# Three VectorE steps in the form with two full operands: normalization, finish and the first product of the combination

## The chip, the cores and the metric

The kernel runs on one core of one Trainium2 chip. Times are device microseconds of that core, from the runs of a program on the chip; where a profile is quoted, its times count from the start of the profiled span. PE in a profile is TensorE (PEld its weight loads), DVE is VectorE, ACT is ScalarE, POOL is GpSimd, SP is SyncE.

## What is computed

A transformer block in the macaron form over 4096 tokens (4 sequences of 1024) of width 128: a half-weighted mixture of experts, a linear attention, and the same mixture once more.

```python
x = L0_attn_x
x = x + 0.5 * _L0_ffn_ref(_layernorm(x), gate_w, expert_bias, w_up, w_down)
x = x + _L0_attn_ref(_layernorm(x), Wq, bq, Wk, bk, Wv, bv, Wo, bo)
x = x + 0.5 * _L0_ffn_ref(_layernorm(x), gate_w, expert_bias, w_up, w_down)
```

The parts of it that the change touches: `_layernorm` is `(x - mean) / sqrt(var + eps)` per token. `_L0_ffn_ref` takes the two best of 8 experts for each token, with weights w1 and w2 that sum to about 1, and computes `out = w1 * y1 + w2 * y2` from the two experts' results; then it normalizes `out` per token, adds its input (the normalized x), and the block adds half of that to x. The attention (16 heads of 64) uses relu features with cosine and sine weights and running sums of key times value.

## The kernel before

All of x lies in SBUF as `x_tok`, 32 tiles of 128 tokens by 128 features in fp32. Work on tokens goes by blocks of four tiles (512 tokens, `TPB = 4`), eight blocks in all; so each per-token step is a loop of four VectorE instructions on 128 x 128 elements. Every engine has its own program, written out in order by hand, and waits for the others on semaphores.

There are three stages. `ffn_*` with k = 0 runs the first mixture: tokens are scattered by GpSimd's indirect DMAs (`scatter`, L636) into rows sorted by expert, 2 x 23 pairs of 128-row tiles go through the up and down products, and the results are gathered back per token by GpSimd (`gather`, L665), two rows for each token. `attention_*` runs 64 steps (8 blocks of 512 tokens by 8 pairs of heads). Then `ffn_*` runs again with k = 1.

The steps that the change touches, all on VectorE:

- `combine` (L674) waits for a block's gathered rows and forms w1 * y1 into `zt` (L681, the first product; one instruction per tile, with w1 as a column of one value per partition), then adds w2 * y2 (L686), takes mean and variance (L691, L695) and var + eps (L698). GpSimd raises that to the power -1/2 (`finish_power`, L672).
- `finish_apply` (L700) subtracts the mean and multiplies by that power in `zt` (L705, the finish; two columns), and adds the block to x (L710).
- `ln_stats`, `ln_power` and `ln_apply` (L404 to L428) do the same for the layer norm ahead of the next stage: statistics (L407, L411, L414), the power on GpSimd (L419), and L426, the normalization, into `xn_new`, which TensorE then transposes.

Each of the three runs 16 times per kernel, four instructions each time: 192 instructions, 48 groups of four. Some of them run within the FFN stages: the first four blocks of each mixture are combined and finished in the second half of its own pairs (`ffn_dve`, L863 to L874), the last four of the second mixture at the very end (L876). The rest sits in the attention: `beside` (L1295) puts the combination of the first mixture's last four blocks and the normalizations for both neighbouring stages into certain steps of attention, always at the same place, behind the low part of the probabilities (L1274) and ahead of the key features (`k_features`, L1232), which end in what ScalarE and TensorE need for the next step.

GpSimd's work in an attention step is, in order: the low part of the features of q (L1376), the low parts of the running sums (L1379, L1380), and the cosine and sine products for the next q (L1358, twice), all TENSOR_TENSOR instructions with operands in SBUF; then extras of some steps, among them one gather or two scatters. `add_input` (L643) adds the normalized input of a mixture to x for 16 tiles in one instruction.

The gating steps of the third quarter (`gating`, L489) also lie beside attention steps. Some of them, as L527 and L533, have a second operand in which one value is repeated over the eight experts (`wide`, L507).

Of the kernel before, what the change touches and what calls it, by code (L numbers as in the profile page):

```python
# [20 lines left out]
P = 128  # L21
B, T, D = 4, 1024, 128
# [21 lines left out]
ALU = mybir.AluOpType  # L44
# [55 lines left out]
def build(nc, d):  # L100

    with ExitStack() as ctx:
# [7 lines left out]
        x_tok = sb("x_tok", [P, NTILE, D])  # L110
# [45 lines left out]
        w12 = sb("w12", [P, 2, NTILE])  # L156
# [159 lines left out]
        def tile_of(t3, n, t):  # L316

            return t3[:, bass.ds(n * TPB + t, 1), :].rearrange("p a d -> p (a d)")
# [102 lines left out]
        def ln_apply(v, r, n):  # L421

            v.wait_ge(ln_rstd, turn(r, n) + 1)
            v.wait_ge(ln_hi, turn(r, n) + 1)
            for t in range(TPB):
                i = nc.vector.tensor_scalar(xn_new[:, t, :], tile_of(x_tok, n, t), mv[:, t, 0:1], rstdh[:, t:t + 1],  # L426
                                            ALU.subtract, ALU.mult)
            i.then_inc(ln_norm, 1)  # L428

        def ln_transpose(pe, r, n):  # L430
# [215 lines left out]
        def rows_of(q):  # L646

            if EARLY <= q < NBLK:
                late = xhl[:, 1, :, :].rearrange("p (b t) f -> p b (t f)", b=2)[:, q % 2, :].bitcast(F32)
                return late.rearrange("p (t s f) -> p t s f", t=TPB, s=2)  # L650
            return yg[q % 2]
# [22 lines left out]
        def combine(v, q):  # L674

            tile0 = (q % 8) * TPB
            v.wait_ge(gath[q % 2], 16 * 2 * TPB * (q // 2 + 1))
            if q:
                v.wait_ge(f["fin_x"], q)
            for t in range(TPB):  # L680
                i = nc.vector.tensor_scalar(zt[:, t, :], rows_of(q)[:, t, 0, :], w12[:, 0, tile0 + t:tile0 + t + 1], None,  # L681
                                            ALU.mult)
            i.then_inc(f["comb_mul"], 1)
            v.wait_ge(f["comb_mul"], q + 1)
            for t in range(TPB):
                i = nc.vector.scalar_tensor_tensor(zt[:, t, :], rows_of(q)[:, t, 1, :], w12[:, 1, tile0 + t:tile0 + t + 1],  # L686
                                                   zt[:, t, :], ALU.mult, ALU.add)
            i.then_inc(f["comb_done"], 1)
            v.wait_ge(f["comb_done"], q + 1)
            for t in range(TPB):  # L690
                i = nc.vector.bn_stats(fst6[:, t, :], zt[:, t, :])  # L691
            i.then_inc(f["fin_st"], 1)
            v.wait_ge(f["fin_st"], q + 1)
            for t in range(TPB):
                i = nc.vector.bn_aggr(fmv[:, t, :], fst6[:, t, :])  # L695
            i.then_inc(f["fin_ag"], 1)
            v.wait_ge(f["fin_ag"], q + 1)
            nc.vector.tensor_scalar(fvar4[:], fmv[:, :, 1], LN_EPS, 4.0, ALU.add, ALU.mult).then_inc(f["fin_var"], 1)  # L698

        def finish_apply(v, q):  # L700

            tiles = slice((q % 8) * TPB, (q % 8 + 1) * TPB)
            v.wait_ge(f["fin_rstd"], q + 1)
            for t in range(TPB):
                i = nc.vector.tensor_scalar(zt[:, t, :], zt[:, t, :], fmv[:, t, 0:1], frstdh[:, t:t + 1],  # L705
                                            ALU.subtract, ALU.mult)
            i.then_inc(f["fin_z"], 1)
            v.wait_ge(f["fin_z"], q + 1)
            v.wait_ge(f["x_sum"], q // 4 + 1)
            nc.vector.tensor_tensor(x_tok[:, tiles, :], x_tok[:, tiles, :], zt[:], ALU.add).then_inc(f["fin_x"], 1)  # L710
# [967 lines left out]
```

## Time and profile before

| | |
|---|---|
| median of 3 runs | 1349.74 us (1349.39 to 1352.24) |
| the profiled execution's own time | 1352.92 us |
| its span | 1351.1 us |
| VectorE busy | 1007.1 us, 75% of the span |
| GpSimd busy | 755.3 us, 56% |
| ScalarE busy | 709.4 us, 53% |
| TensorE busy | 954.6 us, 71% |
| mean granted TensorE clock | 0.911 of full speed |

The profile is of one execution. Busy time is the time in which an engine had an instruction in work, and an instruction that has begun and is held by something counts as busy; so a long duration of a short instruction is a wait of a kind that the idle time doesn't show. Consecutive VectorE instructions overlap a little, as the next begins before the last has written its end. The chain of waits is followed back from the last instruction: at each step to what released it, or to the instruction before it on its engine.

### The profile page before, as it was taken

Reading aid. Unit: us, or ns where it says so; the run is one execution under the profiler, and the core shown is the slowest. Engines: PE = TensorE matmul, PEld = TensorE weight load, DVE = VectorE, ACT = ScalarE, POOL = GpSimd, SP = SyncE. Lnnn points to the kernel's source line nnn. Section 1 sums busy time; section 2 is a strip of 40 time slices with the busy share of each in tenths; the row PEclk is TensorE's granted clock in tenths of the full one; section 3 lists DMA queues with packets and bytes.
Section 4 is the critical chain, followed back from the end, with each engine's and each line's share of the span. In section 5 each row is a group of like instructions: output and inputs, shape, how many; then the busy total and the mean of one; then the engine's idle time right before and its main releaser. Section 6 shows DMA issues by size and latency. Waiting matters only on the chain.

```text
span 1351.1 us, 32918 instructions
## 1 busy us (share of the span) xinstructions
PE 954.6 (71%) x12872; PEld 756.6 (56%) x12872; DVE 1007.1 (75%) x2109; ACT 709.4 (53%) x1014; POOL 755.3 (56%) x635
## 2 busy tenths in 40 slices
PE   4203498787997797797878888878979585578810
PEld 3202388675776575575656666656657473457710
DVE  7884375697888889889899888888888673337834
ACT  2100376465775575665656676747757463346600
POOL 2277602552876676576666565558878506453354
PEclk9998699898998898998999999999999797689965
DMA  9312133330000000000000000000000122223231
GB/s 332 136 75 72 55 88 87 89 89 25 8 10 8 7 8 6 7 8 7 6 8 2 2 2 2 2 7 16 13 14 13 36 68 75 63 77 84 82 88 53
DMA packets 69508, 61.77 MB, mean 46 GB/s; under 512 B 8304, under 2 KB 60016, under 8 KB 69104
## 3 DMA queue, kind: packets, MB, share of 16 engines
q1 hardware_dynamic: 60448, 42.64, 10.3%
q0 software_dynamic: 8192, 16.79, 4.0%
q8 instruction: 109, 1.79, 0.5%
q14 instruction: 39, 0.32, 0.1%
q10 hardware_dynamic: 720, 0.23, 0.1%
HBM read 30.80 MB, written 28.84 MB: 44 GB/s over the span
## 4 chain that ended last, share of the span: by engine, by line
DVE 25%; PE 25%; issue 19%; POOL 19%; ACT 9%; another core or an unknown queue 1%; DMA 1%; DVEq 0%; POOLq 0%; ACTq 0%; SPq 0%
POOL xs L636 5%; POOL arena_a L1376 5%; DVE arena_c L828 3%; DVE arena_a L1232 3%; PE bank L1043 3%; ACT arena_c L1153 3%; POOL arena_a L1358 3%; PE bank L967 3%; DVE xn_new L426 2%; POOL arena_b L665 2%; PE bank L969 2%; PE bank L968 2%; PE bank L742 2%; PE bank L744 2%; PE bank L743 2%
## 5 line engine op out<-in xcount | busy, mean ns | idle before, releaser
L803 ACT ACTIVATE arena_c<-bank,s_pre 128x1024 f32<-128x1024 f32 x92 | 102.4, 1113 | 240.6 <-PE bank L744 115.7
L636 POOL DMA_INDIRECT xs<-xhl,slot_idx x128 | 146.6, 1145 | 97.4 <-issue 56.9
L665 POOL DMA_INDIRECT arena_b<-ys,slot_idx x96 | 105.7, 1101 | 123.5 <-DMA ys<-arena_b 95.8
L1376 POOL TENSOR_TENSOR arena_a<-arena_a 128x1024 f16<-128x1024 f32 x64 | 139.8, 2185 | 53.3 <-ACT arena_a L1153 52.4
L1358 POOL TENSOR_TENSOR arena_a<-arena_b,trig_rows 128x512 f32<-128x512 f32 x128 | 160.0, 1270 | 8.2 <-issue 8.2
L757 PE MATMUL bank<-wdn_hi,arena_c 128*128 x736 | 133.2, 222 | 27.4 <-issue 17.3
L1153 ACT ACTIVATE arena_c<-arena_a 128x1024 f16<-128x1024 f32 x64 | 67.7, 1058 | 159.0 <-DVE arena_a L1232 159.0
L759 PE MATMUL bank<-wdn_lo,arena_c 128*128 x736 | 133.2, 222 | 20.2 <-issue 20.2
L758 PE MATMUL bank<-wdn_hi,arena_c 128*128 x736 | 133.3, 222 | 17.5 <-issue 17.2
L828 DVE SCALAR_TENSOR_TENSOR arena_c<-arena_c,s_h 128x1024 f16<-128x1024 f32 x92 | 123.6, 1343 | 20.4 <-ACT arena_c L808 17.3
L1153 ACT ACTIVATE arena_b<-arena_b 128x512 f16<-128x512 f32 x128 | 80.0, 626 | 64.4 <-DVE arena_b L1257 61.2
L1257 DVE TENSOR_TENSOR arena_b<-bank,decay 128x512 f32<-128x512 f32 x128 | 82.5, 686 | 40.0 <-PE bank L1043 39.4
L743 PE MATMUL bank<-arena_b,wup_hi 128*128 128x256 f16 x368 | 107.5, 292 | 6.1 <-issue 6.0
L742 PE MATMUL bank<-arena_b,wup_hi 128*128 128x256 f16 x368 | 107.9, 293 | 3.9 <-issue 3.1
L835 DVE COPY arena_b<-bank 128x256 f32<-128x256 f32 x92 | 39.1, 425 | 95.2 <-remote 60.5
L744 PE MATMUL bank<-arena_b,wup_lo 128*128 128x256 f16 x368 | 107.2, 291 | 3.6 <-issue 3.6
L808 ACT ACTIVATE arena_c<-arena_c,s_h 128x1024 f16<-128x1024 f32 x92 | 105.7, 1149 | 3.0
L1379 POOL TENSOR_TENSOR arena_c<-arena_c 128x130 f16<-128x130 f32 x64 | 33.5, 523 | 126.5 <-ACT arena_c L1202 126.5
L1274 DVE TENSOR_TENSOR arena_b<-arena_b 128x1024 f16<-128x1024 f32 x64 | 86.6, 1353 | 18.5 <-ACT arena_b L1153 18.5
L967 PE MATMUL bank<-wo_hi,arena_c 128*128 128x128 f16 x256 | 49.4, 228 | 69.2 <-DVE arena_c L1241 69.2
L1147 ACT ACTIVATE arena_b<-bank,bq_kept 128x512 f32<-128x512 f32 x128 | 87.4, 683 | 18.9 <-PE bank L969 15.3
L1232 DVE SCALAR_TENSOR_TENSOR arena_a<-bank,trig_cols 128x512 f32<-128x512 f32 x128 | 82.3, 683 | 16.6 <-PE bank L969 15.8
(227 smaller groups left out, 3764.0 us busy)
## 6 DMA issues: line engine op xcount, KB each, us to landing
arena_b<-xs SPq DMA_DIRECT2D x92, 128.0 KB
ys<-arena_b SPq DMA_DIRECT2D x92, 128.0 KB
xs<-arena_c SPq DMA_DIRECT2D x2, 3072.0 KB, 18.5
arena_a<-in_w_up SPq DMA_DIRECT2D x1, 2048.0 KB, 13.6
arena_b<-in_w_down SPq DMA_DIRECT2D x1, 2048.0 KB, 14.1
xs<-xhl,slot_idx POOLq DMA_INDIRECT x128
out_x<-x_tok SPq DMA_DIRECT2D x8, 256.0 KB
arena_b<-ys,slot_idx POOLq DMA_INDIRECT x96
```

What stands on the lines that cost most here:

```text
L636: nc.gpsimd.indirect_dma_start(d["xs"][half], bass.IndirectOffsetOnAxis(slot_idx[:, half, choice, t:t + 1], axis=0), xhl[:, half, t, :], N ...
L665: nc.gpsimd.indirect_dma_start(rows_of(q)[:, t, choice, :], None, d["ys"][half], bass.IndirectOffsetOnAxis(slot_idx[:, half, choice, at:at ...
L742: nc.tensor.matmul(dst, w_hi, x_hi, start=True, stop=False)
L743: nc.tensor.matmul(dst, w_hi, x_lo, start=False, stop=False)
L744: i = nc.tensor.matmul(dst, w_lo, x_hi, start=False, stop=True)
L757: nc.tensor.matmul(dst, hi, w_hi, start=(c + s == 0), stop=False, skip_group_check=True)
L758: nc.tensor.matmul(dst, lo, w_hi, start=False, stop=False, skip_group_check=True)
L759: i = nc.tensor.matmul(dst, hi, w_lo, start=False, stop=(c + s == CH), skip_group_check=True)
L828: nc.vector.scalar_tensor_tensor(h_lo[G % 4], h32[G % 2], s_h[:, 0:1], h_hi[G % 4], ALU.mult, ALU.subtract).then_inc(f["lo_done"], 1)
L1153: nc.scalar.activation(dst, src, ACT.Copy, scale=scale).then_inc(done, 1)
L1358: i = nc.gpsimd.tensor_tensor(q_trig[h], q_relu[h], trig_rows[:, bass.ds(u * BLK, BLK)], ALU.mult)
L1376: nc.gpsimd.tensor_tensor(q_lo, arena_a[:, 0:2 * BLK], q_hi, ALU.subtract).then_inc(a["q_lo_done"], 1)
```

## The change

In the three loops the VectorE operation is another one. Before, it is tensor_scalar: one full operand of 128 x 128 and one or two scalars, each a column of one value per partition. Now it is scalar_tensor_tensor: (first operand, op, scalar), op, second operand, where the second operand is the column of before, named as a full 128 x 128 operand by repeating it along the row. Where there was a mean to subtract, it stays a column scalar; in the first product the scalar is the constant 1.0. What is computed is the same.

```diff
@@ ln_apply
             for t in range(TPB):
-                i = nc.vector.tensor_scalar(xn_new[:, t, :], tile_of(x_tok, n, t), mv[:, t, 0:1], rstdh[:, t:t + 1],
-                                            ALU.subtract, ALU.mult)
+                i = nc.vector.scalar_tensor_tensor(xn_new[:, t, :], tile_of(x_tok, n, t), mv[:, t, 0:1],
+                                                   rstdh[:, t:t + 1].to_broadcast([P, D]), ALU.subtract, ALU.mult)
@@ combine
             for t in range(TPB):
-                i = nc.vector.tensor_scalar(zt[:, t, :], rows_of(q)[:, t, 0, :], w12[:, 0, tile0 + t:tile0 + t + 1], None,
-                                            ALU.mult)
+                i = nc.vector.scalar_tensor_tensor(zt[:, t, :], rows_of(q)[:, t, 0, :], 1.0,
+                                                   w12[:, 0, tile0 + t:tile0 + t + 1].to_broadcast([P, D]), ALU.mult,
+                                                   ALU.mult)
@@ finish_apply
             for t in range(TPB):
-                i = nc.vector.tensor_scalar(zt[:, t, :], zt[:, t, :], fmv[:, t, 0:1], frstdh[:, t:t + 1],
-                                            ALU.subtract, ALU.mult)
+                i = nc.vector.scalar_tensor_tensor(zt[:, t, :], zt[:, t, :], fmv[:, t, 0:1],
+                                                   frstdh[:, t:t + 1].to_broadcast([P, D]), ALU.subtract, ALU.mult)
```

The normalization ahead of the first mixture (`first_ln_apply`, L352) keeps its form. The number of instructions and their order are the same on every engine; lines behind L681 move down by one.

## Rows read from the trace of the kernel before

**Rows 1.** The page, chain that ended last: shares of the span by engine.
```profile
DVE 25%; PE 25%; issue 19%; POOL 19%; ACT 9%; another core or an unknown queue 1%; DMA 1%; DVEq 0%; POOLq 0%; ACTq 0%; SPq 0%
```

**Rows 2.** Chain of waits in order of time: start us, us, what.
```profile
413.02 2.71 DVE zt L681 x4
...
441.32 2.14 DVE xn_new L426 x2
...
451.75 2.79 DVE zt L705 x4
...
916.32 2.53 DVE xn_new L426 x2
```

**Rows 3.** Timeline of VectorE, 439.5 to 447 us: start, us, engine, line, operation.
```profile
440.70 2.76 DVE L426 TENSOR_SCALAR xn_new<-x_tok,mv,rstdh 128x128 f32<-128x128 f32 x4
443.38 1.28 DVE L1232 SCALAR_TENSOR_TENSOR arena_a<-bank,trig_cols 128x512 f32<-128x512 f32 x2
```

**Rows 4.** Timeline of GpSimd, 439.5 to 447 us.
```profile
440.80 0.52 POOL L1379 TENSOR_TENSOR arena_c<-arena_c 128x130 f16<-128x130 f32 x1 [1.33 <-ACT arena_c L1202]
441.28 0.87 POOL L1380 TENSOR_TENSOR arena_c<-arena_c 128x390 f16<-128x390 f32 x1
442.11 2.49 POOL L1358 TENSOR_TENSOR arena_a<-arena_b,trig_rows 128x512 f32<-128x512 f32 x2
```

**Rows 5.** Timeline of VectorE, single instructions of the group at 440.70.
```profile
441.32 0.91 DVE L426 TENSOR_SCALAR xn_new<-x_tok,mv,rstdh 128x128 f32<-128x128 f32 x1
...
442.15 1.31 DVE L426 TENSOR_SCALAR xn_new<-x_tok,mv,rstdh 128x128 f32<-128x128 f32 x1
```

**Rows 6.** VectorE timeline in the first FFN; last row L681's durations, ns min/median/max.
```profile
256.35 0.87 DVE L681 TENSOR_SCALAR zt<-arena_b,w 128x128 f32<-128x128 f32 x4
257.25 1.14 DVE L686 SCALAR_TENSOR_TENSOR zt<-arena_b,w,zt 128x128 f32<-128x128 f32 x4
...
296.09 1.11 DVE L426 TENSOR_SCALAR xn_new<-x_tok,mv,rstdh 128x128 f32<-128x128 f32 x4
...
L681 DVE TENSOR_SCALAR zt<-arena_b,w x48: 273/280/369, 256.4 to 1338.9; 128x128 f32<-128x128 f32 x48
```

**Rows 7.** Timeline of VectorE: two-operand instructions behind disturbed groups.
```profile
415.75 1.25 DVE L686 SCALAR_TENSOR_TENSOR zt<-xhl,w,zt 128x128 f32<-128x128 f32 x1
...
454.56 1.66 DVE L710 TENSOR_TENSOR x_tok<-x_tok,zt 128x512 f32<-128x512 f32 x1
```

**Rows 8.** Timeline of VectorE, 831 to 847 us: gating beside attention.
```profile
833.34 0.53 DVE L527 TENSOR_TENSOR gsel<-gt,gcol 128x128 f32<-128x128 f32 x1
...
843.07 0.90 DVE L533 TENSOR_TENSOR gt<-gt,gcol 128x128 f32<-128x128 f32 x1
844.00 1.24 DVE L534 TENSOR_TENSOR gt<-gt,rank 128x128 f32<-128x128 f32 x1
```

**Rows 9.** Timeline of GpSimd, 832 to 847 us.
```profile
832.80 0.92 POOL L1380 TENSOR_TENSOR arena_c<-arena_c 128x390 f16<-128x390 f32 x1
...
842.95 0.88 POOL L1380 TENSOR_TENSOR arena_c<-arena_c 128x390 f16<-128x390 f32 x1
843.78 2.58 POOL L1358 TENSOR_TENSOR arena_a<-arena_b,trig_rows 128x512 f32<-128x512 f32 x2
```

**Rows 10.** Timeline at the start of the second mixture, GpSimd and VectorE.
```profile
1075.98 4.77 POOL L643 TENSOR_TENSOR x_tok<-x_tok,xnh 128x2048 f32<-128x2048 f32 x1
1076.31 4.52 DVE L426 TENSOR_SCALAR xn_new<-x_tok,mv,rstdh 128x128 f32<-128x128 f32 x1
```

**Rows 11.** Timeline of VectorE and GpSimd near the end of attention.
```profile
1053.03 3.56 DVE L1274 TENSOR_TENSOR arena_b<-arena_b 128x1024 f16<-128x1024 f32 x1
...
1054.62 0.87 POOL L1380 TENSOR_TENSOR arena_c<-arena_c 128x390 f16<-128x390 f32 x1
```

**Rows 12.** Instructions of lines L1274 and L1479: duration ns min/median/max, first and last start, forms.
```profile
L1274 DVE TENSOR_TENSOR arena_b<-arena_b x64: 1224/1226/3555, 336.0 to 1053.0; 128x1024 f16<-128x1024 f32 x64
...
L1479 DVE TENSOR_SCALAR wk_hi<-arena_a,s_w x1: 749/749/749, 100.1 to 100.1; 128x1024 f16<-128x1024 f32 x1
```

## The prediction, made blind

> **What bounds the kernel.** I read the chain of waits first. VectorE and TensorE hold a quarter of it each and GpSimd 19% [rows 1], so no engine alone sets the time; what counts is which wait ends last at each place. Among the longest pieces of the chain in order of time are the three changed lines themselves [rows 2]: in the attention stage the four instructions of one block of 512 tokens take 2.71 us (first product), 2.79 us (finish), and for the normalization 2.14 us for the last two of the four alone. Of such pieces there are ten of the normalization, four of the first product and four of the finish, from 413.02 to 916.32.
>
> Then the timeline of VectorE around one such place [rows 3]: four normalization instructions from 440.70, 2.76 us together, and right behind them the key features (L1232) that the next step waits for. The same work away from GpSimd takes 1.11 us [rows 6]. The reader is to see the difference, 1.65 us, and where it comes from: GpSimd runs four TENSOR_TENSORs back to back in just that time [rows 4], and the changed instructions stop and go with them. The third (441.32, 0.91 us, [rows 5]) ends at 442.23, which is 0.08 us after GpSimd's L1380 (441.28 + 0.87 = 442.15); the fourth (442.15 + 1.31 = 443.46) ends 0.08 us after the first of the two L1358 (half of the pair: 442.11 + 1.27 = 443.38). So each gets through in a slit between two GpSimd instructions. VectorE works 1.1 us and waits the rest.
>
> There are 19 such groups of four on the attention stage's path: 11 normalizations, 4 first products, 4 finishes. The other 29 of the 48 groups (5, 12 and 12) lie in the FFN stages and the tail, where GpSimd issues gathers or rests. One of those is special: the last normalization stands 4.52 us behind the 4.77 us addition L643 [rows 10].
>
> **The change part by part.** Nothing moves: 192 VectorE instructions change their operation, in place, with the same waits and signals; no queue sees another order. Two costs are new, one could fall away.
>
> *The bare price of the new form.* Four of the old form take 1.11 us with two column scalars and 0.87 us with one [rows 6]; so a column costs 0.24 per four. The new form with one column scalar stands in the trace already: L686, 1.14 us for four [rows 6]. Normalization and finish keep one column scalar (the mean), so they go from 1.11 to 1.14, +0.03 a group. The first product keeps none (an immediate): 1.14 - 0.24 = 0.90 against 0.87, again +0.03. For the 29 undisturbed groups: 29 x 0.03 = 0.9 us. VectorE's work in the second FFN halves is mostly on the chain, but some six groups in the tail hide behind the gathers of GpSimd; I take 0.7.
>
> Here a rule speaks against the change. The rows say 0.03 us per four. The Trainium skill, "VectorE: DVE Perf Modes", section "The perf-mode tier table", has tensor_scalar on fp32 in SBUF at two elements a cycle and two-tensor operations at one; from its 1227 and 2293 ns for 2048 elements I estimate 67 ns more for 128, which over 192 instructions would be 12.8 us of VectorE time instead of 192 x 8 ns = 1.5. The trace agrees in part: the slope is there, see the last rival, but in these short instructions the dropped column scalar pays for most of it.
>
> *Does the wait go?* The new form reads two full SBUF operands. L686 is of that form: the first of its four, right behind a disturbed first product, takes 1.25 us at 415.75 [rows 7], as against four in 1.14 undisturbed. L710 takes 1.66 [rows 7] though both its operands are full. And the case with a repeated column as the second operand is in the trace too: the gating steps L527 and L533 (second operand: one value repeated over the experts) take 0.53 and 0.90 in the attention stage, L534 1.24 [rows 8], each until a GpSimd instruction is over: L533 ends at 843.97, L1380 at 842.95 + 0.88 = 843.83 [rows 9]. So I take it that the new form waits for the same four GpSimd instructions as the old. This is the step on which the sign rests.
>
> *The price of the interleaving.* Two things get a little longer. A blocked instruction of two operands ends 0.14 us after the GpSimd instruction (843.97 - 843.83), the old form 0.08: +0.06 for the last of the four. And GpSimd, which comes next in turn, is held longer: L1380 takes 0.92 at 832.80 with a gating step ahead of it, against 0.87 behind the old form; the pair L1358 takes 2.58 at 843.78 with two ahead, against 2.49 [rows 4, 9]. That is 0.045 us each. In one group of four, GpSimd's L1379 ends 0.01 later, L1380 and the first L1358 0.045 each, and the fourth instruction 0.06: 0.16 us. With finish and first product a two-operand instruction follows (L710, L686) that waits for the second L1358, one more turn in place of the 0.06: about 0.15. 19 x 0.16 = 3.0 us, all on the path, since the chain runs through these groups [rows 2]. What is late next is L1232, and behind it ScalarE's copy and the products of the next step.
>
> Bounds: below, 0 if GpSimd's delay disappears in its own start-up; above, if each of four turns costs 0.05, the end 0.06 and the first one 0.1, 0.36 x 19 = 6.8. I take 3.0, as the rows for it are of the same length (128 x 128) and the same GpSimd instructions.
>
> *The special one.* The normalization behind L643 waits the same 4.5 us; its end moves by 0.06 + 0.03: +0.1.
>
> *What could fall away.* Beside GpSimd's gathers single instructions of the old form take some 0.1 us longer (L681 between 273 and 369 ns on the gathered rows, [rows 6]); no row shows that of the new form in the same place. From -0.4 to +0.4 in total; I take 0.
>
> **Sum**: 3.0 + 0.7 + 0.1 = +3.8 us. On the profiled execution's own 1352.92 (span 1351.1) that gives 1356.7. The median of the runs shown, 1349.74, is 3.2 lower, and they spread by 2.9; the median is what is compared, so the forecast is 1353.5. Working bounds: -0.4 to +8.1, the latter with 0.9 + 0.4 beside the 6.8.
>
> A second uncertainty is the phase. L1274 takes 1.23 us in most of its 64 runs [rows 12] and 3.56 at 1053.03 [rows 11]: it came while L1376 ran, L1379 and L1380 followed without a slit, and it only got in after 1054.62 + 0.87. Whether such a wait occurs depends on tenths of a microsecond, which this change moves; I give it 3 us either way.
>
> **The rivals.**
>
> *The wait goes (faster; chance 0.07).* If a column repeated were fetched once, it would not compete with GpSimd. Place: the 19 groups. 11 normalizations gain 1.65 each, 18; each finish gains about 2.5, as L710 then meets L1380 instead of the second L1358, 10; the first products 0.4 each, 2, as L686 takes over their waits; the last normalization 4. About -34 us: 1316. For it: one value per partition need not be read 128 times. Against: L533 and L527. It decides from the first group on: the second instruction at 441 would take 0.35, not 0.44 or more.
>
> *An unbroken run (faster; 0.05).* The four could follow each other so closely that GpSimd gets no turn between them, and then wait for nobody. The groups fall to 1.14 us, GpSimd starts up to 1 us later. 11 x 1.65 plus 8 x some 2.7 is 40; GpSimd's delay gives back perhaps a quarter: about 1320. Against: the old form follows without a pause too, and GpSimd comes in after each one.
>
> *No slit (slower by far; 0.04).* If the two-operand form missed the slits as L1274 did at 1053, the second instruction would wait until the second L1358 is over (442.11 + 2.49 = 444.60), and the group would end about 1.8 us later: 11 x 1.8 + 8 x 0.9 = 27, so 1377. Against: L527, L533 and L534 found theirs.
>
> *The full stream price (slower; 0.04).* 1024 elements cost 1.226 us with two operands and 0.749 in the old operation [rows 12]: 0.5 ns an element, 65 ns for 128. If that came on top in full, the undisturbed groups would cost 29 x 0.26 = 7.5 instead of 0.9, in all about +10.5: 1360. This is the rule's case.
>
> *It doesn't reach the time (0.08).* The steps after a group could absorb 0.16 us, since engines wait elsewhere too: about 1350. For it: GpSimd holds 19% of the chain itself [rows 1], and where it is the bound, VectorE's lateness is free. Against: eighteen of the nineteen groups are pieces of the chain [rows 2].
>
> **How the numbers follow.** Main case 0.72. A difference under 0.2%, 2.7 us, can't be told from none for this kernel. The sum of 3.8 lies just beyond; with the bounds and the phase I split the main case into 0.46 slower, 0.24 same, 0.02 faster. Faster: 0.07 + 0.05 + 0.02 = 0.14. Same: 0.24 + 0.08 = 0.32. Slower: 0.46 + 0.04 + 0.04 = 0.54. The range runs from 1346 (the sum's lower bound and the phase: 1349.74 - 0.4 - 3) to 1360 (upper bound 1357.8 and part of the phase, which is the full-price rival too); outside are the two faster rivals, the missing slits and the main case's edges, together just under 0.2.
>
> **What the profile would show.** Right: the four at a place like 440.70 take 2.85 to 2.95 us as a group, still with one GpSimd instruction between each; L1380 there 0.91 to 0.93, the L1358 pair 2.53 to 2.58; undisturbed fours 1.14 and 0.90; about 4.5 us before the last normalization. Wrong: a group of 1.1 to 1.2 us in the attention stage (the wait went, or an unbroken run: then L1379 shows which, unchanged or 0.8 us longer); one of 4.5 us (no slit); undisturbed fours of 1.35 (full price); or groups as I say and steps no longer (not reached).

## The result, and the profile after

The changed kernel is **slower by 1.3%**: 1369.28 us (median of 8 runs, 1366.50 to 1376.80) against 1352.74 us of the kernel before in the same series (8 runs, 1348.83 to 1356.80); ratio 1.0133, 95% interval 1.0108 to 1.0158. A second series gave 1.0132 (1.0077 to 1.0187). Runs more than 1.5% above the fastest of the same kernel in their series count as slow, and are left out of every ratio and of the medians of before that stand beside one. The forecast was +3.8 us; by medians +16.5 was measured in the first series, and +14.8 in the second (1365.84 against 1351.05). The direction was right, the size was not, and the time lies outside the range.

The profiled execution of the changed kernel took 1367.01 us (span 1365.1), 14.1 us more than that of before. The line numbers behind 681 are one higher than before (L705 is now L706, L1358 is L1359).

The place that the prediction argued from first, timeline of VectorE after the change around the group of four normalizations that answers to [rows 3] and [rows 5]:

```profile
450.31 2.92 DVE L426 SCALAR_TENSOR_TENSOR xn_new<-x_tok,mv,rstdh 128x128 f32<-128x128 f32 x4
...
451.00 0.96 DVE L426 SCALAR_TENSOR_TENSOR xn_new<-x_tok,mv,rstdh 128x128 f32<-128x128 f32 x1
...
451.89 1.35 DVE L426 SCALAR_TENSOR_TENSOR xn_new<-x_tok,mv,rstdh 128x128 f32<-128x128 f32 x1
```

GpSimd beside it, answering to [rows 4]:

```profile
450.41 0.52 POOL L1380 TENSOR_TENSOR arena_c<-arena_c 128x130 f16<-128x130 f32 x1 [1.33 <-ACT arena_c L1203]
450.90 0.92 POOL L1381 TENSOR_TENSOR arena_c<-arena_c 128x390 f16<-128x390 f32 x1
451.78 2.58 POOL L1359 TENSOR_TENSOR arena_a<-arena_b,trig_rows 128x512 f32<-128x512 f32 x2
```

The group takes 2.92 us in place of 2.76, still with one GpSimd instruction between each two of its own: +0.16 where 0.16 was forecast, and L1381 at 0.92 and the pair L1359 at 2.58 are the numbers forecast for them. Away from GpSimd, VectorE's timeline in the first FFN answers to [rows 6]:

```profile
261.48 0.89 DVE L681 SCALAR_TENSOR_TENSOR zt<-arena_b,w 128x128 f32<-128x128 f32 x4
...
306.85 1.13 DVE L426 SCALAR_TENSOR_TENSOR xn_new<-x_tok,mv,rstdh 128x128 f32<-128x128 f32 x4
```

That is 0.89 and 1.13 for 0.87 and 1.11: +0.02 a group, forecast was 0.03. And the last normalization, the special one, waits 4.59 us behind L643 in place of 4.52 [rows 10]. Over all groups it is the same: 18 of the 19 in the attention stage take 0.16 to 0.18 us longer (the nineteenth took 3.83 us at 915.0 before and 2.92 after), and of the 28 ordinary ones outside it 23 take 0.02 or 0.03 longer, while five that had run longer than the others before got 0.04 to 0.07 shorter. So the local steps of the sum are as forecast, and together they make about 3 us, not 14. The rest lies elsewhere.

To find it I numbered the matmuls of each trace from 0 in order of time; every trace holds 12872 of them in the same order, so the time between two of them can be compared between kernels. Between the traces of before and after:

| stretch | matmuls | before, us | after, us | difference |
|---|---|---|---|---|
| to the first FFN's second half | 0 to 1100 | 215.0 | 214.6 | -0.4 |
| its early gathers | 1100 to 1300 | 23.5 | 29.1 | +5.6 |
| | 1300 to 1420 | 9.9 | 10.0 | +0.1 |
| its later gathers | 1420 to 1700 | 28.7 | 34.8 | +6.1 |
| its end | 1700 to 2200 | 51.8 | 50.2 | -1.6 |
| attention | 3400 to 9100 | 473.8 | 477.1 | +3.3 |
| second FFN and tail | 9100 to the last | 378.5 | 379.8 | +1.3 |

Matmul 1300 starts at 262.2 us after the change and the first changed instruction at 261.48, so the +5.6 of the second line stands ahead of nearly all that the change could do. TensorE's waits show what both places have in common. Waits of TensorE, 257 to 303 us before, and 262 to 307 after (engine, line, tile, what it waited for: us in total, times, longest):

```profile
PE bank L727 <- DVE arena_b L824: 2.0, 2, 1.2
PE bank L757 <- issue: 1.2, 3, 0.4
PE bank L759 <- issue: 1.2, 3, 0.4
```

```profile
PE bank L759 <- issue: 2.7, 6, 1.0
PE bank L758 <- issue: 2.2, 4, 1.1
PE bank L760 <- issue: 2.0, 3, 1.2
```

"Issue" is time in which TensorE waited for no semaphore; with its smaller rows it comes to 3.6 us before and 7.1 after. One such place after the change, the chain of waits from 293 us (start us, us, what):

```profile
293.12 0.22 PE bank L759
293.45 0.41 issue
293.85 0.22 PE bank L759
294.18 0.44 issue
294.62 0.22 PE bank L759
294.89 0.42 issue
295.31 0.22 PE bank L758
```

TensorE moves on every 0.7 us or so, by one to four matmuls, in the middle of a product whose operands are all there. I call this a stall below. The granted clock falls during it: it is at full speed when this stall begins, drops to the lower level (1.2 GHz) at 296.1 us and stays there until 303.0. Over matmuls 1420 to 1700 it is 0.94 on the mean before and 0.85 after, and TensorE is busy for 26.8 us in place of 23.9; so one half of the +6.1 there is empty time, and the other half longer matmuls.

And GpSimd's gathers of the FFN stages (L665), over the eight of one block there, differ between the two kernels. Durations in ns (min/median/max), first and last start, of before and after:

```profile
L665 POOL DMA_INDIRECT arena_b<-ys,slot_idx x8: 947/1100/1827, 279.4 to 290.7; - x8
```

```profile
L665 POOL DMA_INDIRECT arena_b<-ys,slot_idx x8: 943/947/1714, 286.9 to 296.7; - x8
```

The median gather is issued in 0.95 us now, in place of 1.10. The addition behind the finish (L710, now L711) shows one reason. VectorE and GpSimd, before:

```profile
267.44 0.69 DVE L710 TENSOR_TENSOR x_tok<-x_tok,zt 128x512 f32<-128x512 f32 x1
...
267.50 1.45 POOL L665 DMA_INDIRECT arena_b<-ys,slot_idx  x1 [0.30 <-issue]
```

and after:

```profile
272.62 0.77 DVE L711 TENSOR_TENSOR x_tok<-x_tok,zt 128x512 f32<-128x512 f32 x1
...
272.66 0.95 POOL L665 DMA_INDIRECT arena_b<-ys,slot_idx  x1 [0.30 <-issue]
```

Before, the addition starts 0.06 us ahead of the gather: it takes 0.69 us, and the gather is held up by 0.5. After, it starts 0.04 us ahead; now the gather takes its bare 0.95 and the addition 0.77. The finish ends 0.02 us later against the gathers, and this turns round who waits for whom. From this came the theory that the experiments test.

### The profile page after: what moved, and what is told of

Read it like the earlier page. It is cut to its first block, busy times and chain, and to the rows that moved or that the text cites. A ratio compares the mean times of both kernels' runs of the same rounds, so it can differ in the third digit from the quotient of the medians.

```text
span 1365.1 us, 32918 instructions
## 1 busy us (share of the span) xinstructions
PE 961.5 (70%) x12872; PEld 761.1 (56%) x12872; DVE 1010.0 (74%) x2109; ACT 709.9 (52%) x1014; POOL 752.3 (55%) x635
## 4 chain that ended last, share of the span: by engine, by line
PE 28%; DVE 21%; POOL 20%; issue 20%; ACT 8%; DMA 1%; another core or an unknown queue 1%; DVEq 0%; POOLq 0%; ACTq 0%; SPq 0%
POOL xs L636 5%; POOL arena_a L1377 5%; POOL arena_a L1359 3%; DVE arena_a L1233 3%; PE bank L1044 3%; ACT arena_c L1154 3%; PE bank L743 3%; PE bank L968 3%; PE bank L745 3%; PE bank L744 2%; PE bank L758 2%; PE bank L759 2%; PE bank L760 2%; POOL arena_b L665 2%; DVE arena_c L829 2%
## 5 line engine op out<-in xcount | busy, mean ns | idle before, releaser
L665 POOL DMA_INDIRECT arena_b<-ys,slot_idx x96 | 100.7, 1049 | 124.7 <-DMA ys<-arena_b 97.0
L1359 POOL TENSOR_TENSOR arena_a<-arena_b,trig_rows 128x512 f32<-128x512 f32 x128 | 161.8, 1284 | 6.8 <-issue 6.8
L758 PE MATMUL bank<-wdn_hi,arena_c 128*128 x736 | 135.3, 224 | 28.0 <-issue 18.2
L759 PE MATMUL bank<-wdn_hi,arena_c 128*128 x736 | 135.1, 224 | 19.0 <-issue 19.0
L836 DVE COPY arena_b<-bank 128x256 f32<-128x256 f32 x92 | 39.1, 425 | 108.9 <-remote 72.4
L758 PEld LDWEIGHTS bank<-wdn_hi,arena_c 128*128 128x128 f16 x736 | 73.9, 100 | 35.9 <-issue 34.7
```

The lines of the kernel that those rows point to most:

```text
L665: nc.gpsimd.indirect_dma_start(rows_of(q)[:, t, choice, :], None, d["ys"][half], bass.IndirectOffsetOnAxis(slot_idx[:, half, choice, at:at ...
L758: nc.tensor.matmul(dst, hi, w_hi, start=(c + s == 0), stop=False, skip_group_check=True)
L759: nc.tensor.matmul(dst, lo, w_hi, start=False, stop=False, skip_group_check=True)
L1359: i = nc.gpsimd.tensor_tensor(q_trig[h], q_relu[h], trig_rows[:, bass.ds(u * BLK, BLK)], ALU.mult)
```

## The experiments

The theories, by the letters that the expectations use: **A**, the forecast's own (turns between VectorE and GpSimd, 0.16 a group); **B**, the changed instructions of the first FFN cost some 11 us there; **C**, chance (the stalls vary between programs, whatever the change); **D**, which came with the first traces, the gathers come closer together and lengthen TensorE's stalls (what VectorE and GpSimd wait for beside each other the expectations call the shared port); **E**, the attention stage gains or loses 1 to 3 us at single places by phase.

### The change by stages

The first kernel is before with a blank line on top:

```diff
+
...
```

> The kernel before with one blank line on top, so every line number is one higher and no instruction differs. Theory A (turns at the port: the change costs 0.16 to 0.17 us in each of 19 groups of the attention stage and 0.03 in the others): same as before within 2 us. Theory B (the changed instructions of the first FFN's second half cost some 11 us there, by way of TensorE's supply): same within 2 us. Theory C (nothing of the change itself: any other program of the same work falls otherwise onto TensorE's stalls between 228 and 330 us): differs by several us, either way.

Measured: ratio 1.0016 (0.9981 to 1.0051). So a program that differs in nothing is the same within 0.5%, and theory C in its plain form can't make up the whole change's 1.3%; but single runs of it went from 1347 to 1366 us, those of before in that series from 1340 to 1366. A few microseconds can't be told from total times, and what follows is read from stretches of the traces as well.

The new form in one stage alone, the attention stage (the same choice for the first product and the finish, with `EARLY <= q < NBLK`):

```diff
-                i = nc.vector.tensor_scalar(xn_new[:, t, :], tile_of(x_tok, n, t), mv[:, t, 0:1], rstdh[:, t:t + 1],
-                                            ALU.subtract, ALU.mult)
+                if (r == 1 and n < NBLK - 1) or (r == 0 and n >= EARLY):
+                    i = nc.vector.scalar_tensor_tensor(xn_new[:, t, :], tile_of(x_tok, n, t), mv[:, t, 0:1],
+                                                       rstdh[:, t:t + 1].to_broadcast([P, D]), ALU.subtract, ALU.mult)
+                else:
...
```

> The new form only in the attention stage: 11 normalizations, 4 first products, 4 finishes, of four instructions each; everything before about 400 us and from the second FFN on as before. Theory A: +3.0 us, all of it between 410 and 920 us. Theory B: +3 us. Theory C: some other number, with the difference already there at 330 us, before the first changed instruction.

Measured: ratio 1.0062 (1.0027 to 1.0098), 4 to 13 us. By the trace, matmuls 3400 to 9100 took 477.5 us, against 470.9 to 473.8 in the four traces of that time with the old form there. That is more than A's 3.0.

The first FFN alone (`r == 0 and n < EARLY`, and `q < EARLY`):

> The new form only in the first FFN: 4 normalizations, 4 first products, 4 finishes. Theory A: +0.4 us. Theory B: +10 to +11 us, all of it there at 330 us. Theory C: any number; the four parts don't add to the whole change's +14 to +17.

Measured: ratio 1.0040 (1.0008 to 1.0072), 1 to 10 us: under what B expected, over A. Matmuls 1300 to 1700 took 46.9 us in this trace and 44.8 with the whole change, 35.9 to 39.1 in the four with the old form there; 1100 to 1300, ahead of the changed instructions, took 18.7 here, the shortest so far. So there are two things in this place, one that goes with the change and one that doesn't.

The second FFN and the tail alone (`r == 1 and n == NBLK - 1`, and `q >= NBLK`):

> The new form only in the second FFN and the tail: 1 normalization, 8 first products, 8 finishes. Theory A: +0.4 us. Theory B: +1 to +3 us, after 1200 us, as in the whole change's trace. Theory C: any number, with the difference there at 330 us already.

Measured: ratio 0.9991 (0.9961 to 1.0022). Nothing that can be told from none. The three parts add to +0.93%, under the whole's 1.32 and 1.33%, but each is known to some 0.3% only.

### The changed kernel again, and the first FFN by lines

> The changed kernel once more, with one blank line on top. The traces so far say: the first FFN's second half holds TensorE stalls (0.70 to 0.73 us steps with no wait behind them) that vary between 8 and 22 us at 233 to 256 us with unchanged instructions, and a second place, matmuls 1420 to 1700 (257 to 303 us), that took 35.9 to 39.1 us in four traces with the old form there and 44.8 and 46.9 in the two with the new one. Theory D (GpSimd's gathers: with the new form the addition L710 reaches the shared port 0.02 us after a gather in place of before it, the gather is not held up by 0.5 us, the gathers come closer together and TensorE's instruction supply stays away longer): that stretch takes 44 to 47 us again, the attention stage 477 (470.9 to 473.8 in the old form), the whole 12 to 18 us over before. Theory C (chance): 36 to 47, and the whole anything from 0 to 18.

Here and in the next expectation the stretch that I called matmuls 1420 to 1700 is 1300 to 1700 by the numbers given for it. It took 43.9 us, the attention stage 480.8, the whole 1.0132 of before (1.0077 to 1.0187): close to what D expected, though the attention stage is 4 us over it.

The new form in the four finishes of the first FFN alone, and then in its normalizations and first products without the finishes:

```diff
+                if q < EARLY:
+                    i = nc.vector.scalar_tensor_tensor(zt[:, t, :], zt[:, t, :], fmv[:, t, 0:1],
+                                                       frstdh[:, t:t + 1].to_broadcast([P, D]), ALU.subtract, ALU.mult)
+                else:
...
```

> The new form only in the four finishes of the first FFN. Theory D: the fifth and the twelfth of the 16 later gathers of that stage take 0.95 us in place of 1.45, as with the whole change, matmuls 1420 to 1700 are slower by 7 us, and the whole by some 5 to 8. Theory C: those gathers 1.45 or 0.95 by chance, the whole within 3 us of before.

> The new form in the four normalizations and four first products of the first FFN, the finishes there as before. Theory D: the two gathers take 1.45 us as before, matmuls 1300 to 1700 take 36 to 39 us, the whole within 2 us of before. If the normalization or the first product carries it: 44 to 47 us and 0.95.

Timeline of GpSimd, the twelfth of the later gathers; first with the finishes alone, then without them:

```profile
290.29 0.94 POOL L665 DMA_INDIRECT arena_b<-ys,slot_idx  x1 [0.30 <-issue]
```

```profile
290.96 1.45 POOL L669 DMA_INDIRECT arena_b<-ys,slot_idx  x1 [0.30 <-issue]
```

As D said. Matmuls 1300 to 1700 took 44.7 us with the finishes and 39.2 without, in one trace each. By total times the two are not told apart: 1.0070 (1.0028 to 1.0113) and 1.0058 (1.0019 to 1.0096), where under 2 us was expected for the second. Since the stretch and the whole disagree there, here are all the traces without pacing; "held" and the two of the attention stage's parts come further down:

| trace | finish, first FFN | 5th and 12th gather, us | 1420 to 1700, us | of it 1600 to 1640 | attention, us |
|---|---|---|---|---|---|
| before | old | 1.45, 1.45 | 28.7 | 4.5 | 473.8 |
| blank line | old | 1.45, 1.45 | 27.3 | 4.6 | 472.7 |
| second FFN alone | old | 1.45, 1.45 | 28.7 | 4.5 | 470.9 |
| attention alone | old | 1.44, 1.45 | 29.1 | 3.5 | 477.5 |
| first FFN without finishes | old | 1.45, 1.45 | 29.3 | 4.1 | 471.7 |
| attention's normalizations | old | 1.45, 1.45 | 30.2 | 4.4 | 476.8 |
| attention's products, finishes | old | 1.45, 1.44 | 34.2 | 8.5 | 474.5 |
| first FFN alone | new | 0.94, 0.94 | 35.8 | 9.6 | 471.7 |
| its finishes alone | new | 0.94, 0.94 | 35.2 | 8.6 | 472.7 |
| changed | new | 0.95, 0.95 | 34.8 | 9.1 | 477.1 |
| changed, again | new | 0.94, 0.94 | 35.3 | 8.5 | 480.8 |
| held | new | 0.94, 0.94, both later | 31.2 | 4.8 | 477.0 |

In this table the fifth and the twelfth gather go with the finish without an exception. The long stall at 1600 to 1640 is there in all four traces with the new finish and free gathers, and in one of seven with the old. The means of 1420 to 1700 are 35.3 and 29.6: the new finishes go with 5.7 us more here.

The twelfth gather's half microsecond doesn't do this alone. In the one old trace with a long stall it took 1.44 us as always. What goes with the stall in every trace of the table is the fourteenth gather: 1.82 or 1.83 us in the six old traces with a short stall and 1.44 in "held", 0.94 or 0.95 in the five with a long one. Before, VectorE's low part of the FFN's hidden layer (L828) starts 0.27 us ahead of it and holds it up:

```profile
287.01 1.28 DVE L828 SCALAR_TENSOR_TENSOR arena_c<-arena_c,s_h 128x1024 f16<-128x1024 f32 x1
...
287.28 1.83 POOL L665 DMA_INDIRECT arena_b<-ys,slot_idx  x1 [0.30 <-issue]
```

After the change the same gather starts 3.6 us ahead of that instruction, and nothing holds it up:

```profile
294.23 0.95 POOL L665 DMA_INDIRECT arena_b<-ys,slot_idx  x1 [0.30 <-issue]
```

By the rows of before, a gather that comes 0.5 us earlier would already be ahead of L828. But L828 needs TensorE's products, and TensorE's stall had begun at 292.97. So the stall and the missed delay may feed each other, and which of them comes first isn't shown.

### Giving the gathers their delay back

```diff
             for part in parts:
                 t, choice = divmod(part, 2)
                 at = (q % 4) * TPB + t
+                if q < EARLY and (q, part) in ((2, 4), (3, 3)):
+                    g.wait_ge(f["fin_x"], q - 1)
```

> The changed kernel, with two waits on GpSimd in the first FFN: the gather that met L710 (L711 there) first is now issued only when that addition is done, for the blocks 2 and 3 (the fifth and the twelfth of the 16 later gathers). This gives the gathers back the half microsecond that the old form's timing took from them, and changes nothing else. Theory D (gathers closer together are what lengthens TensorE's stalls): matmuls 1600 to 1640 take 4 to 5 us in place of 8.5 to 9.1, matmuls 1420 to 1700 some 28 to 30 in place of 35. If instead the new form itself slows TensorE's stretch, it stays at 35. The whole: 3 to 6 us under the changed kernel by D, which its spread of 10 us hardly shows.

Timeline of GpSimd, the twelfth gather and those behind it:

```profile
285.03 0.94 POOL L667 DMA_INDIRECT arena_b<-ys,slot_idx  x1 [4.18 <-DVE x_tok L713]
286.28 0.94 POOL L667 DMA_INDIRECT arena_b<-ys,slot_idx  x1 [0.30 <-issue]
287.52 1.44 POOL L667 DMA_INDIRECT arena_b<-ys,slot_idx  x1 [0.30 <-issue]
```

Waits of TensorE, 257 to 300 us:

```profile
PE bank L730 <- DVE arena_b L827: 5.9, 5, 2.1
PE bank L762 <- issue: 0.5, 1, 0.5
```

The new form stays, two gathers come later, and TensorE's stalls in this stretch fall from about 7 us to 0.5. Matmuls 1600 to 1640 took 4.8 us, as expected; 1420 to 1700 took 31.2, a little over the 28 to 30. One gather had to wait 4.18 us, and TensorE then waited 5.9 us for VectorE's copies (L827); I put the surplus down to that. The whole: 1361.52 us, ratio 1.0082 (1.0044 to 1.0119). So the new form costs TensorE nothing by itself here; the distance of the gathers does. The delay given back is larger than the 0.5 us that was lost, so this run, with its one trace, doesn't show how much of it is needed.

### Pacing the scatters and gathers of the kernel before

Each scatter of the second half of the rows, and each gather of the FFN stages, waits for the one before it:

```diff
                 for choice in range(2):
+                    if half and 2 * t + choice:
+                        g.wait_ge(scat[half], 16 * (2 * HALF * k + 2 * t + choice))
                     nc.gpsimd.indirect_dma_start(
...
+                if part and not EARLY <= q < NBLK:
+                    g.wait_ge(gath[q % 2], 16 * (2 * TPB * (q // 2) + part))
                 nc.gpsimd.indirect_dma_start(
```

> The kernel before with its GpSimd scatters of the second half of the rows (L636, 32 in each FFN) and its gathers of both FFNs paced: each waits until the one before it has landed. The arithmetic is the same. Theory D says that TensorE's stalls come from scatters and gathers that follow each other at 1.25 us: the stalls at 130 to 160 us (22 us in before) and at 233 to 256 (8 to 22) shrink to a third or less, and the kernel gets faster by 10 to 30 us unless the rows are then late for the first products. If the stalls have another cause they stay as long, and the kernel is the same or slower by what the gathers come late, 5 to 15 us.

This missed as a whole, and hit in what it said of the stalls. Total 1462.07 us, ratio 1.0849 (1.0792 to 1.0907): the rows come 2.5 to 5 us apart, and TensorE then waits for them. But the stalls are gone, all but 0.5 us from 100 to 350 us. Before, waits of TensorE from 128 to 157 us:

```profile
PE bank L758 <- issue: 9.5, 4, 3.2
PE bank L757 <- issue: 7.1, 5, 2.5
PE bank L759 <- issue: 6.4, 5, 1.8
```

With every scatter paced there is no wait of TensorE at all from 118 to 150 us, and matmuls 150 to 175 take 1.5 us in place of 27.9 (granted clock 1.00 in place of 0.56). The DMA view tells what else differs: queues, kind, packets, MB, share of the 16 DMA engines' time, of before from 121 to 159 us, then from 159 to 161:

```profile
q0 software_dynamic: 800, 1.64, 10.9%
q1 hardware_dynamic: 830, 0.40, 3.6%
...
q1 hardware_dynamic: 258, 0.12, 30.0%
q8 instruction: 1, 0.02, 2.9%
```

and with paced scatters, 121 to 136 us:

```profile
q1 hardware_dynamic: 2541, 1.22, 30.1%
q0 software_dynamic: 160, 0.33, 5.7%
q8 instruction: 2, 0.03, 1.0%
```

q0 carries GpSimd's scatters, q8 blocks of instructions (16 KB each), one for every 78 to 179 matmuls, so I take them for TensorE's. Before, no block arrives for 38 us, while the scatters follow each other at 1.27 us until 151.1; paced, blocks come at 126.7 and 132.7 us. It is tempting to call the late block the cause, but the order speaks against it. TensorE's stall ends at 156.4 us, 3.1 us ahead of the block at 159.5. That block comes when 192 matmuls have started, and the paced kernel's at 126.7 when 207 have. So blocks come at about the same place of the program in both, and the missing ones may be what the stall leaves behind. The DMA engines were a seventh busy before, so it isn't their bandwidth. What holds TensorE stays open; shown is that the stall goes when the scatters are further apart.

Two milder forms of the same, in the kernel before. Every second scatter waits (`if half and choice:`):

> The kernel before with only the scatters of the second half of the rows paced, and less: every second one waits until the one before it has landed, a mean distance of some 1.9 us in place of 1.27. In the run with every one waiting (2.5 us apart) TensorE's stalls at 130 to 160 and 1129 to 1168 us were gone, but the rows came late. Theory D: matmuls 150 to 175 take under 5 us in place of 28, the first FFN's second half starts at about 195 to 205 us in place of 229 to 237, the kernel is faster by 25 to 45 us. If any pair of scatters 1.27 us apart is enough to stall TensorE, half of the stalls stay: faster by 10 to 15.

Measured: 1338.72 us, ratio 0.9919 (0.9879 to 0.9959). Matmuls 150 to 175 take 1.5 us as D said, and up to matmul 2200 the trace gained 22 us; the whole gained less than I expected, since the second FFN gave 8 us back (there the rows come late) and 12 us of stalls appear beside the gathers (from 205 to 250 us). The later gathers, which are free here, agree with the table: with the old finish the fourteenth took 0.94 us and matmuls 1600 to 1640 took 8.1.

With the gathers paced as well (`if choice and q % 8 < 4:`), on the kernel before and on the changed one:

> As the one before, and the gathers of the FFN stages paced in the same way (every second one waits for the one before). Theory D: no TensorE stalls in 230 to 300 us either; but the gathers come 1.9 us apart and may be late for the first products: from 5 us slower to 10 faster than with paced scatters alone.

> The changed kernel with the same paced scatters and gathers. Theory D: with the stalls gone the new form costs only what it costs in the attention stage and its 0.03 us a group: 3 to 7 us more than the paced kernel with the old form, and the FFN stages within 2 us of it. If the new form costs TensorE time by itself in the first FFN, the difference is 12 us or more.

Measured: 1345.88 us, ratio 0.9968 (0.9937 to 0.9998), and 1350.40, ratio 0.9990 (0.9953 to 1.0027). In the first trace 0.5 us of stalls are left from 100 to 290 us. With the stalls gone the two forms differ by 4.5 us of median, 12 runs each. Their traces' attention stages took 470.9 and 477.9 us.

### The attention stage by lines

The new form in its 11 normalizations alone, and in its four first products and four finishes alone:

> The new form only in the attention stage's 11 normalizations. Read is matmul 3400 to 9100 of the trace (437 to 911 us in before), which took 470.9 to 473.8 us in the traces with the old form there and 477.0 to 480.8 with the new. Theory A (turns at the port add up): 11 groups of 0.17, of which most lie in this stretch: +1.5 to +1.9 over the old form's mean of 472.4. Theory E (the step after a group falls behind or ahead of GpSimd's run of instructions by these tenths, and gains or loses 1 to 3 us at single places): any value between -3 and +6, at few places, with the regular +0.1 to +0.2 at the others.

> The new form only in the attention stage's four first products and four finishes. Theory A: 8 groups of 0.15, +1.2 over 472.4, and this and the run with the normalizations add up to the +5 to +6 of the whole only if the groups cost more than measured. Theory E: any value between -3 and +6, the two don't add up to the whole, and the differences sit at single places of 1 to 3 us.

Each was run once, with its trace. The stage took 476.8 us (+4.4 on the 472.4 of the old form's traces) and 474.5 (+2.1). A expected +1.5 to +1.9 and +1.2; the second is within 0.7 us of the longest old trace (473.8) and settles little, but the first lies 2.5 us over, and the means of all traces (+5.7) more. So A falls as the whole cause. Of E, half holds: the excess sits at single places, but the two parts add to 6.5, close to the whole's +5.7. One such place: behind the group at 706 us in before, L1274 waits for ScalarE, before and after:

```profile
716.48 1.23 DVE L1274 TENSOR_TENSOR arena_b<-arena_b 128x1024 f16<-128x1024 f32 x1 [0.23 <-ACT arena_b L1153]
```

```profile
727.79 1.23 DVE L1275 TENSOR_TENSOR arena_b<-arena_b 128x1024 f16<-128x1024 f32 x1 [1.12 <-ACT arena_b L1154]
```

In 11 traces with the old form and 7 with the new, four of 15 equal stretches of the stage (380 matmuls each) hardly vary within a form and are 0.16 to 0.17 us longer with the new one, as forecast. Four others carry most of the excess by their means, +1.4 (the one shown), +1.1, +0.7 and +0.6, and vary by up to 3.6 us within a form.

### Faster than both

The scatters paced in the first FFN alone (`if half and choice and k == 0:`), on the kernel before and on the changed one:

> The kernel before with paced scatters (every second one waits for the one before) in the first FFN alone. In the trace with this in both FFNs the first FFN gained 22 us up to matmul 2200 and the second lost 8, where its rows came late. Theory D: 22 us faster than before, 17 to 27. If the gain is given back in the stages that follow: under 10.

> The changed kernel with the same paced scatters in the first FFN. Theory D: the gathers there are not paced, so the first FFN's second half still has stalls for the finishes to lengthen: 8 to 13 us more than the paced kernel with the old form. Were the stalls' length chance alone, 4 to 6 more (the attention stage's share).

Measured: 1334.32 us, ratio 0.9786 (0.9747 to 0.9824), where before took 1363.23 in that series: 24 to 34 us faster than it; expected were 17 to 27. The changed kernel with the same pacing: 1343.35, ratio 0.9869 (0.9828 to 0.9910), 9.0 more, as D expected. Here the fourteenth gather took 1.44 us and matmuls 1600 to 1640 took 4.2 with the old form, 0.95 and 9.1 with the new.

With the gathers of each FFN's first two blocks paced too (`if choice and q % 8 < 2:`):

> The kernel before with paced scatters in the first FFN and, in both FFNs, the gathers of the first two blocks paced (every second one waits for the one before); the later gathers as before. By the traces so far the early gathers' stalls cost TensorE 10 to 15 us in each FFN, and the blocks 2 and 3 are the ones that came late when paced. Theory D: 8 to 20 us faster than with the paced scatters alone (28.9 under before), so 35 to 48 under before. If the early gathers too come late, no gain over that version.

> The changed kernel with the same pacing. Theory D: the attention stage costs 5 to 6 us more as in every trace with the new form; the stalls by the finishes remain possible at the gathers of blocks 2 and 3, which here lie elsewhere against the additions: 5 to 12 us more than the same pacing with the old form. Under 3 us would speak against both.

Measured: 1317.30 us against 1345.75 of before, ratio 0.9788 (0.9726 to 0.9849), and 1330.04, ratio 0.9897 (0.9837 to 0.9957). The medians are 28.5 and 15.7 under before, where 35 to 48 was expected for the first; against the scatters' pacing alone (0.9786) no gain is shown. The old form is 12.7 us ahead of the new, just over the 5 to 12 expected. Here too the finishes turned round who waits; timeline of GpSimd, the twelfth to the fourteenth of the later gathers, old form and new:

```profile
262.88 1.45 POOL L669 DMA_INDIRECT arena_b<-ys,slot_idx  x1 [0.30 <-issue]
264.63 0.95 POOL L669 DMA_INDIRECT arena_b<-ys,slot_idx  x1 [0.30 <-issue]
265.88 1.82 POOL L669 DMA_INDIRECT arena_b<-ys,slot_idx  x1 [0.30 <-issue]
```

```profile
261.18 0.94 POOL L669 DMA_INDIRECT arena_b<-ys,slot_idx  x1 [0.30 <-issue]
262.43 0.94 POOL L669 DMA_INDIRECT arena_b<-ys,slot_idx  x1 [0.30 <-issue]
263.68 0.94 POOL L669 DMA_INDIRECT arena_b<-ys,slot_idx  x1 [0.30 <-issue]
```

The fourteenth, the last of the three, took 1.82 us and 0.94; matmuls 1600 to 1640 take 6.2 us in the first and 10.0 in the second.

## Why the prediction was wrong

**Right: the wait stays.** The new form stops for the same four GpSimd instructions, so the rivals of an unbroken run and of a wait that goes both fell, and no group took 4.5 us (no missing slit).

**Right: the prices of a group.** 0.16 forecast and 0.16 measured beside GpSimd, 0.03 and 0.02 away from it. That is also the end of the rival of the full stream price: L681 takes 280 ns before [rows 6], and 284 after, both medians. The 67 ns that were estimated from the Trainium skill, "VectorE: DVE Perf Modes", section "The perf-mode tier table", stand against these 4 ns; the measurement decides.

**Wrong: "What could fall away".** This step looked at what GpSimd's gathers do to the changed instructions (some 0.1 us each, put at 0), and not at what these do to the gathers, nor at what the gathers do to TensorE. What it did look at came out inside its -0.4 to +0.4: five groups got 0.27 us shorter in all. The runs put 5.7 us beside it: the finish ends 0.02 us later against the gathers, the addition behind it no longer holds two gathers up, 0.5 us each, a third one isn't held up either, and TensorE's stalls grow. That the distance of the gathers matters is shown by the kernel with two gathers held back, and that pacing removes the stalls by the paced kernels. Why TensorE stalls beside gathers that follow closely stays open. The sign is the odd part: GpSimd is faster here, and the kernel slower.

**Mis-sized: the attention stage.** The term was 19 x 0.16 = 3.0; by the traces matmuls 3400 to 9100, which hold 16 of the 19 groups, cost 5.7 (472.4 to 478.1, means of 11 and 7). The 0.16 are there in the groups, 2.6 in this stretch. The other 3 us I put down to the phase, which the prediction named, gave 3 us either way and left out of the sum. It did not average out: the means of the same few places are later with the new form. Why these places fall to the slow side was read only for the one shown, and that not to its end; it stays open.

**The account.** 5.7 in the attention stage, 5.7 at the later gathers of the first FFN and 0.3 in the 29 groups outside attention are 11.7 us, against 16.5 and 14.8 measured in the two series by medians; the first series' interval begins at 14.6. So 3 to 5 us are not accounted for. Single programs differ by as much: matmuls 1100 to 1300 alone took 18.7 to 29.2 us in the traces without pacing, with next to nothing changed ahead of them. That the changed kernel met more of that is a guess, and not shown.

**The rival "doesn't reach the time"** fell too. The range's upper end of 1360 came from groups and phase; it had no room for a stage in which TensorE stalls with nothing to wait for, though the trace of before had 23 us of such stalls from 128 to 157 us, and "issue" held 19% of the chain [rows 1].

## What to carry to other kernels

Where an engine that issues DMAs is held up by another, ask what runs better because of that delay: here the gathers that came faster cost more (5.7 us) than the slower instructions themselves (about 3). Large shares of "issue" on the chain are a stage of their own, to be looked into before a change is summed up by its instructions; pacing the scatters, two lines, was worth more than the whole change cost. And where a program has chance in it of the size of the effect, compare stretches between the same two instructions over many traces, as the total time won't tell.

## What the runs showed of the hardware

- **TensorE stalls beside GpSimd's scatters and gathers when they follow closely.** With scatters 1.27 us apart TensorE took 27.9 us for 25 matmuls, with no semaphore to wait for; with every second scatter waiting, 1.5 us. The Trainium skill, "Runtime: NRT & Kernel Launch", section "Instruction fetch mechanics", has the sequencer fetch the next block through a DMA queue of its own while it works on the current one, at a cost that is mostly hidden; the 16 KB of a block agree with q8's packets. That a late block makes the stall isn't shown: the stall ends at 156.4 us and the block comes at 159.5.
- **0.02 us decide who waits.** An addition of two operands that starts 0.06 us ahead of a gather is done in 0.69 us and makes the gather take 1.45; at 0.04 us the gather takes 0.95 and the addition 0.77. The Trainium skill, "SBUF — State Buffer", section "Who interferes with whom", says that the order of issue decides who blocks whom. The traces agree at 0.06 us, where the addition comes first and the gather is held up. At 0.04 us the addition starts first by the profile too, and yet the gather isn't held up; the time of starting alone doesn't tell the order there.
- **The new form doesn't stop for a gather.** Beside the gathers of the first FFN the first two finishes of the old form have a third instruction of 435 and 440 ns among ones of 340 to 346; those of the new form take 343 to 347 each.
